# The causal mask of the score maxima: from two matmuls on TensorE to an added operand on VectorE

## The edit

The bf16 triangle and the two mask matmuls are dropped. A float32 mask of 384 columns lies in SBUF, zero but for its last 128 columns, which hold the triangle; a slice of it that ends with the triangle fits each tile of queries. VectorE's three reductions become a fused instruction with two inputs, which adds mask and scores, multiplies by -1, takes the minimum along the row into `nmax`, and writes the elementwise result as bf16 to a new buffer that nobody reads. The waits ahead of it are made with `wait_apart`, which adds a semaphore increment as an instruction of its own where the value waited for is that of a loop (the four steps in the loop, of ten).

```diff
--- before.py
+++ after.py
@@ -119,7 +119,9 @@
         gate = sb("gate", [128, KC, E])
         ident = sb("ident", [128, 128])
         ident_bf = sb("ident_bf", [128, 128], BF16)
-        mask_bf = sb("mask_bf", [128, 2, 128], BF16)
+
+        mask = sb("mask", [128, TP])
+        masked_scores = sb("masked_scores", [128, NT, TP], BF16)
         iota_e = sb("iota_e", [128, E])
 
 
@@ -498,18 +500,14 @@
                         pe.wait_ge(stack_in[h // HH], 16 * 12 * (m + 1))
                     q, k = Qs[1 - p], Ks[1 - p]
                     wait(pe, mxa_done, H * m + h)
-                    pe.matmul(mx[:, 0, 256:T], ident_bf[:], mask_bf[:, 0, 0:T - 256], start=True, stop=False, skip_group_check=True)
-                    pe.matmul(mx[:, 0, 0:T], q[0:SROWS, h, 256:TP], k[0:SROWS, h, 0:T], start=False, stop=True,
-                              skip_group_check=True).then_inc(mxa_ready, 1)
+                    pe.matmul(mx[:, 0, 0:T], q[0:SROWS, h, 256:TP], k[0:SROWS, h, 0:T], start=True, stop=True).then_inc(mxa_ready, 1)
 
                 def maxima_scores_b(h):
 
                     q, k = Qs[1 - p], Ks[1 - p]
                     wait(pe, mxb_done, H * m + h)
-                    pe.matmul(mx[:, 1, :].rearrange("p (a c) -> p a c", a=2)[:, :, 0:128], ident_bf[:], mask_bf[:], start=True, stop=False, skip_group_check=True)
-                    pe.matmul(mx[:, 1, 0:128], q[0:SROWS, h, 0:128], k[0:SROWS, h, 0:128], start=False, stop=False, skip_group_check=True)
-                    pe.matmul(mx[:, 1, 128:384], q[0:SROWS, h, 128:256], k[0:SROWS, h, 0:256], start=False, stop=True,
-                              skip_group_check=True).then_inc(mxb_ready, 1)
+                    pe.matmul(mx[:, 1, 0:128], q[0:SROWS, h, 0:128], k[0:SROWS, h, 0:128], start=True, stop=True)
+                    pe.matmul(mx[:, 1, 128:384], q[0:SROWS, h, 128:256], k[0:SROWS, h, 0:256], start=True, stop=True).then_inc(mxb_ready, 1)
 
                 def exp_scores(h):
                     if h % HH == 0:
@@ -994,12 +992,19 @@
                 def bank(name, k):
                     return work[:, plan(s, name, k)[0], :]
 
+                def masked_maxima(t, h, scores):
+
+                    keys = scores.shape[1]
+                    return nc.vector.tensor_tensor_reduce(
+                        masked_scores[:, t, 0:keys], scores, mask[:, 256 - 128 * t:256 - 128 * t + keys], -1.0, -NEG,
+                        ALU.add, ALU.min, nmax[:, t, h:h + 1])
+
                 def maxima(h):
-                    dve.wait_ge(mxa_ready, H * m + h + 1)
-                    nc.vector.tensor_reduce(nmax[:, 2, h:h + 1], mx[:, 0, 0:T], AX.X, ALU.max, negate=True).then_inc(mxa_done, 1)
-                    dve.wait_ge(mxb_ready, H * m + h + 1)
-                    nc.vector.tensor_reduce(nmax[:, 0, h:h + 1], mx[:, 1, 0:128], AX.X, ALU.max, negate=True)
-                    nc.vector.tensor_reduce(nmax[:, 1, h:h + 1], mx[:, 1, 128:384], AX.X, ALU.max, negate=True).then_inc(mxb_done, 1)
+                    wait_apart(dve, mxa_ready, H * m + h + 1)
+                    masked_maxima(2, h, mx[:, 0, 0:T]).then_inc(mxa_done, 1)
+                    wait_apart(dve, mxb_ready, H * m + h + 1)
+                    masked_maxima(0, h, mx[:, 1, 0:128])
+                    masked_maxima(1, h, mx[:, 1, 128:384]).then_inc(mxb_done, 1)
 
                 def conv_evac(t):
                     n = NT * f + t
@@ -1253,12 +1258,12 @@
         @block.gpsimd
         def _(pool):
             nc.gpsimd.memset(ident[:], 0.0).then_inc(pool_const, 1)
-            nc.gpsimd.memset(mask_bf[:], 0.0).then_inc(pool_const, 1)
+            nc.gpsimd.memset(mask[:], 0.0).then_inc(pool_const, 1)
             pool.wait_ge(pool_const, 2)
             nc.gpsimd.affine_select(out=ident[:], in_=ident[:], pattern=[[-1, 128]], compare_op=ALU.not_equal, fill=1.0,
                                     base=0, channel_multiplier=1).then_inc(pool_const, 1)
 
-            nc.gpsimd.affine_select(out=mask_bf[:], in_=mask_bf[:], pattern=[[0, 2], [-1, 128]], compare_op=ALU.is_ge,
+            nc.gpsimd.affine_select(out=mask[:, 256:TP], in_=mask[:, 256:TP], pattern=[[-1, 128]], compare_op=ALU.is_ge,
                                     fill=NEG, base=0, channel_multiplier=1).then_inc(pool_const, 1)
             nc.gpsimd.iota(iota_e[:], pattern=[[1, E]], base=0, channel_multiplier=0,
                            allow_small_or_imprecise_dtypes=True).then_inc(pool_const, 1)
```

## The program it belongs to

```python
scores = jnp.einsum('bhki,bhqi->bhkq', k, q) / math.sqrt(HS)
mask = jnp.arange(n)[:, None] <= jnp.arange(n)[None, :]
scores = jnp.where(mask, scores, jnp.float32(NEG_INF))
prob = jax.nn.softmax(scores, axis=2)
combined = jnp.einsum('bhkq,bhkl->bhql', prob, v)
```

## Where the time went without the edit

| what | value |
|---|---|
| timed executions, median (lowest to highest) | 828.33 us (821.75 to 832.0) |
| span of the profiled execution | 829.9 us |
| busy in the span: TensorE, VectorE, ScalarE, GpSimd | 616.3, 522.4, 276.3, 406.5 us |
| 166 to 228 us (attention): TensorE, VectorE busy of 62 us | 56.73, 50.03 us |
| 228 to 290 us (attention): TensorE, VectorE busy of 62 us | 53.09, 45.86 us |
| heads whose maxima are formed from 166 to 352 us | 57 |
| start of the longest waits for keys in four steps | 93.46, 140.75, 187.57, 234.96 us |

### One profiled run, no edit

How to read it: one execution, slowest core, us unless ns; L and a number is a source line. 1 busy time by engine, 2 the same in 40 slices (tenths; PEclk the granted TensorE clock), 3 DMA queues, 4 the chain that set the end, 5 groups by cost and what they waited for, 6 DMA issues and landing times.

```text
span 829.9 us, 16635 instructions
## 1 busy us (share of the span) xinstructions
PE 616.3 (74%) x4011; PEld 440.4 (53%) x4012; DVE 522.4 (63%) x1830; ACT 276.3 (33%) x596; POOL 406.5 (49%) x643
## 2 busy tenths in 40 slices
PE   3837599999878879789877687999899998950000
PEld 3524365656546556465544265877777777740000
DVE  2418476786867748678673145477777777756443
ACT  0201245463544525445444333333333333310000
POOL 3303154546939548386564755125555555543221
PEclk9769899999999989999987579799999999985555
DMA  4072745529175581763915553834444454416562
GB/s 141 27 119 30 121 56 87 91 55 169 54 135 116 97 146 53 119 129 86 152 59 195 222 165 123 220 103 151 149 135 150 133 153 148 130 53 207 189 199 101
DMA packets 87267, 103.07 MB, mean 124 GB/s; under 512 B 13987, under 2 KB 77374, under 8 KB 86832
## 3 DMA queue, kind: packets, MB, share of 16 engines
q1 hardware_dynamic: 73840, 75.89, 39.7%
q0 software_dynamic: 11840, 24.98, 9.3%
q10 hardware_dynamic: 1536, 1.61, 1.0%
HBM read 59.30 MB, written 44.73 MB: 125 GB/s over the span
## 4 chain that ended last, share of the span: by engine, by line
PE 47%; DMA 16%; DVE 10%; issue 10%; POOL 8%; SPq 5%; ACT 3%; DVEq 0%; POOLq 0%; ACTq 0%
PE ex L710 14%; DMA yc<-results 7%; PE pv L722 7%; PE work L558 4%; PE work L703 4%; DMA Ks<-qk_scratch 4%; PE pv L542 3%; DMA qk_scratch<-qkp 3%; SPq L334 3%; PE work L579 3%; POOL expert_rows L1301 2%; PE mx L717 2%; ACT P L778 2%; DVE nmax L999 1%; POOL P L1312 1%
## 5 line engine op out<-in xcount | busy, mean ns | idle before, releaser
L1390 POOL DMA_INDIRECT results<-scaled,place_i x108 | 106.2, 984 | 112.2 <-issue 58.6
L710 PE MATMUL ex<-w,rowsT 128*128 (+1 forms) x528 | 139.3, 387 | 0.3 <-ACT rowsT L876 0.3
L778 ACT ACTIVATE P<-ex 128x742 f32<-128x742 f32 x120 | 94.6, 789 | 72.7 <-PE ex L530 69.3
L1301 POOL DMA_INDIRECT expert_rows<-n,row_i x96 | 101.4, 1056 | 32.5 <-issue 21.9
L710 PEld LDWEIGHTS ex<-w,rowsT 128*128 128x128 f32 x528 | 91.4, 193 | 9.7 <-issue 1.0
L999 DVE TENSOR_REDUCE nmax<-mx 128x1 f32<-128x371 f32 x128 | 68.6, 536 | 36.7 <-PE mx L502 32.4
L1312 POOL TENSOR_SCALAR_AFFINE_SELECT P<-P 128x256 f32<-128x256 f32 x128 | 52.5, 410 | 67.0 <-ACT P L778 65.7
L876 ACT ACTIVATE rowsT<-work 128x256 f32<-128x256 f32 x132 | 50.4, 383 | 94.0 <-PE work L703 85.3
L722 PE MATMUL pv<-w,hiddenT 128*128 (+1 forms) x264 | 79.9, 385 | 0.0
L1168 DVE COPY hiddenT<-mx 128x128 f32<-128x128 f32 x132 | 38.3, 291 | 58.2 <-PE mx L717 58.2
L558 PE MATMUL work<-convw,xT 128*128 128x256 f32 (+1 forms) x240 | 63.5, 418 | 7.3 <-DVE u L1007 7.3
(11 more groups left out here) (190 smaller groups left out, 1301.5 us busy)
## 6 DMA issues: line engine op xcount, KB each, us to landing
rows<-expert_rows SPq DMA_DIRECT2D x132, 134.5 KB, 2.1
qk_scratch<-qkp SPq DMA_DIRECT2D x16, 556.5 KB, 5.2
Qs<-qk_scratch SPq DMA_DIRECT2D x96, 92.8 KB, 3.6
Ks<-qk_scratch SPq DMA_DIRECT2D x96, 92.8 KB, 5.4
yc<-results SPq DMA_DIRECT2D x16, 512.0 KB, 6.2
w<-w_in SPq DMA_DIRECT2D x3, 2176.0 KB, 14.7
yc<-results SPq DMA_DIRECT2D x8, 460.0 KB
expert_rows<-n SPq DMA_DIRECT2D x24, 134.5 KB
```

Source lines behind the costliest of these rows:

```text
L710: mm = pe.matmul(ex[:, u % 2, 0:2 * HID], rowsT[:, u % 2, 128 * c:128 * (c + 1)], w13[:, c, bass.ds(e, 1), :].rearrange("p a h -> p (a h)" ...
L778: nc.scalar.activation(P[:, h % 8, :, :], scores_bank(h, M)[:, :, 0:T], ACT.Exp).then_inc(exp_done, 1)
L1301: nc.gpsimd.indirect_dma_start(out=expert_rows, out_offset=bass.IndirectOffsetOnAxis(ap=row_i[0:ROWS[t], n:n + 1], axis=0), in_=n2[0:ROWS[ ...
L1390: nc.gpsimd.indirect_dma_start(out=results, out_offset=bass.IndirectOffsetOnAxis(ap=place_i[:, u:u + 1], axis=0), in_=scaled[:, u, :], in_ ...
```

## Forecast, written ahead of the run

Neither TensorE nor VectorE alone was taken to bound the attention; they alternate by head. Per step 10 x 0.25 - 6 x 0.16 = 1.5 us, about 12 over eight steps, 7 after hiding: 835 us, range 818 to 858.

## On the chip

Slower: a run takes 1.2% more time than it did.

The kernel after the change takes 838.78 us (median of four, 836.62 to 840.6) against 828.42 us of the kernel before (821.75 to 832.0): a ratio of 1.0125, 95% interval [1.0078, 1.0172]. The change costs about 10 us, where 7 were forecast.

A forecast was written before the change was run, and what follows sets the result against it.

The forecast's parts named there:

- two terms: Attention steps: VectorE's added 10 x 0.25 us less TensorE's saved 6 x 0.16 us, 1.5 us slower per step.
- the transfers of the keys: At the end of each step: would hide part of the roughly 12 us loss, leaving 7 us.
- VectorE pays about 0.25 us in each of the ten heads of sixteen that it binds: Attention heads: fused instructions add about 0.2 us a head; with separated waits in looped steps, together about 0.25 us.
- another two-input instruction: Price basis: 602 ns over 371 PSUM elements, 66 ns more; 60 to 80 ns estimated for each of three reductions.
- The separated waits: Looped steps: two waits on top per head, one showing 0.04 us on VectorE's queue and a similar gap behind.
- The count of ten and six heads: Attention: of sixteen heads, ten counted as bound by VectorE and six by TensorE.
- TensorE gains 0.16 us in each of the six heads that it binds: Attention heads: removing two mask matmuls, 0.05 and 0.11 us on the chain, saves TensorE 0.16 us a head.
- TensorE's busy share: Attention steps of about 47 us: TensorE busy 85 to 90% of the stretch, yet idle before some heads' first score matmul.
- TensorE's term: Attention steps: a gain of 6 x 0.16 us per step from the removed mask matmuls.

## Afterwards

### Why the prediction was right in its number and wrong in its reasons

The main cause: the mask matmuls, dropped to save TensorE's time, had kept TensorE at work. Without them it does less, stands idle longer, and is granted half its clock in more of the attention (82.4 us against 41.6 us between 60 and 460 us). Taking the two matmuls out of the kernel before, with no other change, gave 837.49 us, a ratio of 1.0123 [1.0061, 1.0185]; the whole change gave 838.78 us, 1.0125 [1.0078, 1.0172]; VectorE's part with the mask matmuls kept gave 829.40 us, 1.0009 [0.9979, 1.0038]. So the dropped matmuls are the cause. That they cost through the clock rests on two things. Matmuls of the same columns at the same place, with results that nobody reads, brought 829.84 us, 1.0059 [1.0024, 1.0094], and the low clock back to 51.2 us. And on the chain of work that ended last TensorE's pieces at the lower clock grew from 30.1 to 54.8 us, which costs 9 to 12 us by an estimate from the same columns at either clock (0.52 and 0.32 us).

- **The number: right, by luck.** 835 us were forecast, within 818 to 858, and 838.78 measured. It came out of two terms that were both wrong, in opposite ways: over eight steps VectorE was to lose 20 us and TensorE to win 8, with 5 of the difference hidden in the transfers of the keys. VectorE's part cost 0.1%, and TensorE's lost the 10 us. Nor did the transfers hide anything: the seven stretches from a step's last exponent to the next step's first took 98.2 us in all, 96.2 before.

- **VectorE pays about 0.25 us in each of the ten heads of sixteen that it binds: wrong.** 0.2 us of it was priced from another two-input instruction that takes 66 ns more than a reduction. The fused instruction takes 540, 419 and 288 ns where the reductions took 536, 412 and 282; its accumulator is read out by a second instruction of 83 ns, which starts with the next fused one. A head's three together grew by 0.04 us (1.06 to 1.10 us, median), not by 0.2. The separated waits, for which the rest was reckoned, cost 0.2% [-0.1%, 0.5%] when put into the kernel before by themselves; they stand only in the four looped steps of ten, while the sum charged them to all heads. The count of ten and six heads comes from no row, and with VectorE's part at nothing no run tests it. The Trainium skill has the rule for the second instruction (VectorE: DVE Perf Modes, the section on two Vector instructions with no wait between them): an operation that also writes out its accumulator is two instructions. The trace agrees, with 384 accumulator reads of 83 ns behind 384 fused instructions.

- **TensorE gains 0.16 us in each of the six heads that it binds: true in a head, wrong in the sum.** Where the clock held, the arithmetic was right: with the matmuls gone, two neighbouring exponents of the convolution heads are 3.1 us apart, where they were 3.3. But TensorE's saved time ends where VectorE must be waited for. In one step (the fourth) the wait for VectorE's normalised output grew from 0.94 to 1.61 us, and the matmuls after it ran at the lower of the two clock levels: 371 columns in 0.52 us, not 0.32. The four heads around it took 11.06 us where they had taken 9.69, while the rest of that step became 0.6 us shorter; the step as a whole went from 50.7 to 51.5 us. (TensorE's busy share, on which the count of heads leaned, was 86 and 92% in the two stretches that were read, not 85 to 90%; nothing hangs on the difference.)

- **What was left out: the clock.** The prediction took TensorE's durations (0.05 and 0.11 us for the two mask matmuls) from rows at the higher clock and assumed that the clock stays. The sign of TensorE's term turned on that: instead of a gain of 1 us in each step, the same part of the change, alone, cost 1.2% of the kernel. The trace before did show the clock at work: the granted share was 0.74 between 300 and 310 us, and 1.00 in the three steps ahead of that one and in the next one. The Trainium skill (TensorE: Matmul & The Clock Gate, Part 1, under what's actually happening) says that "the default state is throttled, and activity releases the throttle". The runs here agree as to activity: the granted clock from 60 to 460 us was 0.95 and 0.94 with the mask matmuls or idle ones in all heads of nearly all steps, 0.92 with idle ones in six heads of sixteen, and 0.90 with none.

- **What stays open.** Idle matmuls at another place, between one exponent and the next head's scores, brought the clock back (0.94) but the time only to 836.26 us, a ratio of 1.0095 [1.0062, 1.0129]. There they lengthen the quickest heads from 1.4 to 1.5 us; that, and a first step with 8.4 us of low clock, make up most of the difference by the trace, but no run took the two apart. So it isn't excluded that the place of the mask matmuls, ahead of the score matmuls, mattered beside the clock. Idle matmuls at the masks' place leave 0.6% [0.2%, 0.9%] over the kernel before, which isn't explained either. Whether the clock falls for the missing work or for the longer waits wasn't separated. And what the change would be worth with the clock held throughout could not be measured, since in these runs the clock came back only with work put back on TensorE.

### What to carry to other kernels

Before dropping work from an engine that is nearly, but not always, the limit, look at what it does with the time: if the next thing is a wait, the saving ends in that wait, and on TensorE less work and more waiting may cost the clock of the matmuls that follow. Read the granted clock by stretch in both traces whenever TensorE's work has become less and the time has not. And test both halves of a change alone: here the half that was to gain caused the loss (837.49 us alone), and the half that was to cost was free within the noise (829.40 us alone).

### What the runs showed of the hardware

- TensorE's granted clock can fall in a stretch without long pauses. In the fourth step after the change it fell to its lower level inside a wait of 1.6 us for VectorE, and in the kernel before it held through a wait of 0.94 us at the same place. The length of the one wait does not settle it: with unread matmuls in the masks' place it fell behind two waits of 0.76 and 0.74 us, and in the kernel before, at 318.9 us, behind one of 0.64 us.
- Removing 256 matmuls of TensorE's 4011 left its busy time where it was (616.3 us before, 616.8 after), because more of the rest ran at the lower clock.
- A fused add-and-minimum over one float32 operand in PSUM and one in SBUF takes as long as a plain reduction over PSUM (540 and 536 ns for 371 elements), although it also writes 371 bf16 results.
- The read-out of VectorE's accumulator (83 ns) overlaps the next fused instruction: in the trace after the change both start at 259.50 us.
